# One matmul with an unread result at the positions of the tail that have no dense work

### What does this kernel compute?

```python
    x = L0_attn_x
    xn = _layernorm(x, axis=-1)
    x = x + _L0_attn_ref(xn, L0_attn_W_qkv) + _L0_ffn_ref(xn, L0_ffn_w_gate, L0_ffn_w_up, L0_ffn_w_down)
    xn = _layernorm(x, axis=-1)
    x = x + _L1_attn_ref(xn, L1_attn_Wq, L1_attn_Wk, L1_attn_Wv) + _L1_ffn_ref(xn, L1_ffn_Wq, L1_ffn_routers, L1_ffn_leaf_keys, L1_ffn_leaf_values, L1_ffn_Wout_w, L1_ffn_Wout_b)
    return x
...
        q = q * cos + _rotate_half_interleaved(q) * sin
        k = k * cos + _rotate_half_interleaved(k) * sin
        attn = jnp.einsum('bhnd,bhmd->bhnm', q, k) * scale
        attn = jax.nn.softmax(attn, axis=-1)
        out = jnp.einsum('bhnm,bhmd->bhnd', attn, v)
        return out.transpose(0, 2, 1, 3).reshape(B, N, C)
```

### What was edited?

At each position of the periods without dense work at which one of the batches still has maxima or exponentials to compute (64 positions of period `NBATCH - 1`, 42 of period `NBATCH`), PE issues one more matmul: 128 columns of the resident weight `Wqk` against its 512 columns, into the first of the three banks of the dense work. Nobody reads the result and no semaphore counts it. At the first of these positions PE waits until the last dense result in that bank has been read.

```diff
+            def keep_clock(n):
+
+                for _ in range(n):
+                    nc.tensor.matmul(bank[0][:, :], Wqk[:, 0, 0, 0:P], Wqk[:, 0, 0, :], start=True, stop=True)
+
...
                             if off == OFF_FIN[g]:
                                 turn_out(b, g)
+                    if not has_dense:
+                        if pos == 0 and lo == 0:
+                            wait_for(pe, read[0], NBATCH - 1, FILLS[0], FILLS[0])
+                        if any(0 <= off - OFF_MAX < UNITS or 0 <= off - OFF_EXP < UNITS for b, off, _ in here):
+                            keep_clock(1)
                     for b, _, step, i in steps(chain, p, par, pos, has_dense, lead):
                         dense(b, step, i)
```

### What did one profiled run look like?

One profiled execution on the slowest core, in us unless ns is written; L12 is line 12 of the kernel. 1 busy time (PEld: TensorE's weight loads), 2 busy tenths in 40 slices (PEclk: granted clock), 3 DMA queues, 4 the chain that ended last, 5 costly groups with the idle time before them and its releaser, 6 DMA issues.

```text
span 2185.4 us, 35572 instructions
## 1 busy us (share of the span) xinstructions
PE 1944.0 (89%) x11030; PEld 1266.6 (58%) x11030; DVE 1432.0 (66%) x2458; ACT 1061.4 (49%) x1660; POOL 942.8 (43%) x1022
## 2 busy tenths in 40 slices
PE   4879899999999899998989999998989999998666
PEld 3757575655657565655656565665656566565111
DVE  9546666767766666776766676776667677676342
ACT  2232545545454454545454454545555454545334
POOL 3544344454544435354443535454444535544000
PEclk8979899999999999999999999999999999999567
DMA  3001001010011101011110101011110100110010
GB/s 109 1 17 38 25 34 47 28 38 31 32 35 38 42 31 38 31 35 34 39 36 31 50 23 38 32 35 36 36 45 30 38 30 29 41 39 26 35 35 11
DMA packets 59845, 76.23 MB, mean 35 GB/s; under 512 B 13553, under 2 KB 34032, under 8 KB 59632
## 3 DMA queue, kind: packets, MB, share of 16 engines
q1 hardware_dynamic: 59632, 73.65, 9.8%
HBM read 13.83 MB, written 8.39 MB: 10 GB/s over the span
## 4 chain that ended last, share of the span: by engine, by line
PE 72%; DVE 7%; issue 5%; SPq 3%; ACT 2%; POOL 1%; DMA 0%; DVEq 0%; POOLq 0%; ACTq 0%
PE dense L307 11%; PE pv L734 9%; PE dense L308 8%; PE dense L309 8%; PE max L710 8%; PE exp L721 5%; PE dense L636 5%; PE dense L661 4%; PE dense L666 4%; DVE negm L1169 3%; SPq L440 3%; PE dense L698 3%; PE dense L593 2%; PE pv L749 1%; PE max L742 1%
## 5 line engine op out<-in xcount | busy, mean ns | idle before, releaser
L1169 DVE TENSOR_REDUCE negm<-max 128x2 f32<-128x1024 f32 x512 | 625.9, 1222 | 370.6 <-PE max L710 367.2
L909 ACT ACTIVATE pe_buf<-exp 128x1024 f32<-128x1024 f32 x512 | 523.7, 1023 | 532.9 <-PE exp L721 526.8
L710 PE MATMUL max<-KS,QS 48*128 48x512 f32 x1024 | 263.6, 510 | 72.2 <-DVE negm L1169 48.4
L734 PE MATMUL pv<-pe_buf,V 128*17 128x512 f32 x2048 | 290.4, 641 | 1.3 <-ACT pe_buf L909 1.1
L721 PE MATMUL exp<-QS,KS 50*128 50x512 f32 x1024 | 233.2, 450 | 23.4 <-DMA QS<-nmT 15.3
L710 PEld LDWEIGHTS max<-KS,QS 48*128 48x128 f32 x1024 | 100.0, 192 | 249.1 <-issue 121.0
L1310 POOL TENSOR_TENSOR y<-y,fo 128x256 f32<-128x256 f32 x64 | 46.7, 729 | 354.7 <-DVE fo L1178 353.4
L1217 POOL TENSOR_TENSOR hv<-hv,rcp 128x704 f32<-128x704 f32 x64 | 88.9, 1389 | 235.2 <-DVE rcp L959 235.2
L1221 POOL TENSOR_TENSOR hv<-hv,hc 128x704 f32<-128x704 f32 (+1 forms) x80 | 132.1, 1651 | 126.5 <-DVE hc L968 126.5
L307 PE MATMUL dense<-Wgu,qT 128*128 128x352 f32 x512 | 186.7, 365 | 0.0
L309 PE MATMUL dense<-Wgu,qT 128*128 128x352 f32 x512 | 165.1, 322 | 0.0
(11 more groups left out here) (203 smaller groups left out, 3964.5 us busy)
## 6 DMA issues: line engine op xcount, KB each, us to landing
QS<-parts SPq DMA_DIRECT2D x768, 32.0 KB
KS<-parts SPq DMA_DIRECT2D x768, 32.0 KB
x<-in_L_attn_x SPq DMA_DIRECT2D x16, 512.0 KB, 3.8
out<-y SPq DMA_DIRECT2D x16, 512.0 KB, 3.0
QS<-nmT SPq DMA_DIRECT2D x128, 8.0 KB
y<-in_L_attn_W_qkv SPq DMA_DIRECT2D x1, 768.0 KB, 8.1
pq<-in_L_ffn_w_down SPq DMA_DIRECT2D x1, 704.0 KB, 9.2
parts<-in_L_ffn_w_gate SPq DMA_DIRECT2D x1, 640.0 KB, 5.4
```

What stands on the lines that cost most here:

```text
L710: last = nc.tensor.matmul(MX[:, a, :], QS[r:r + KDATA, j, t * P:(t + 1) * P], KS[r:r + KDATA, j, :], start=True, stop=True)
L734: last = nc.tensor.matmul(PV[q:q + D + 1, :], V1[:, par, m, h, :], pe_buf[:, v % NE, :], start=(m == 0), stop=(m == T - 1))
L909: nc.scalar.activation(pe_buf[:, s:s + 2, :], EX[:, :, :], ACT.Exp, scale=D ** -0.5).then_inc(exp_done, 1)
L1169: nc.vector.tensor_reduce(negm[:, g % 2, t, a:a + 2], MX[:, :, :], AX.X, ALU.max, negate=True)\
```

### What were the times without the change?

| | before |
|---|---|
| median of the runs | 2196.85 us |
| the profiled execution: its own time, its span | 2187.15 us, 2185.4 us |
| PE busy | 1944.0 us (89%) |
| VectorE busy | 1432.0 us (66%) |
| ScalarE busy | 1061.4 us (49%) |
| GpSimd busy | 942.8 us (43%) |
| mean granted clock of TensorE, 600 to 1600 us | 0.96 |
| 2000 to 2050 us: PE busy, granted clock | 36.56 us, 0.67 |
| 2050 to 2100 us: PE busy, granted clock | 32.81 us, 0.61 |
| 2100 to 2150 us: PE busy, granted clock | 30.84 us, 0.76 |
| 2150 to 2186 us: PE busy, granted clock | 20.39 us, 0.60 |

### Did it help?

New time over old: 0.9968, so close to no change.

| | before | after |
|---|---|---|
| median of the runs measured together (7 each) | 2192.71 us (2191.49 to 2198.03) | 2188.33 us (2183.01 to 2188.99) |
| ratio after to before, 95% interval | | 0.9968 (0.9955 to 0.9981) |
| the profiled execution | 2187.15 us | 2186.03 us |

The kernel is a little faster: by 0.32% (7.0 us) by the ratio over all runs, by 4.4 us (0.20%) by the two medians, which still lies inside the interval. The two profiled executions differ by only 1.1 us.

The account below looks back on a forecast made before the run. The tail was taken as bound by PE's low clock and SyncE's transfers: gains up to 16 us and perhaps 5 us, half lost, against 13 us of cost, a third hidden, net about -3 us: 2193 us, between 2179 and 2209 us.

Parts of the forecast that it names:

- That the clock is low in the tail, and that more work raises it: Last 170 us or so: clock 0.50 between 2020 and 2030 us though 83% busy; 106 added matmuls should keep it higher.
- That the clock still falls in each wait for a transfer: Tail: no product runs during a transfer wait, so the clock falls there; half of the gain counted lost.
- Where the gain lies: Whole tail: about 33 us of PE pieces on the chain at the lower clock give back up to 16 us.
- this limit: Chain from 1985 us on: 27.8% is SyncE issuing transfers of the stacks, which no PE clock shortens.
- What a product costs: Each added 512-column matmul: 0.47 us at the higher clock, 0.9 us at the lower; 50 to 95 us of PE work.
- The last head group: Last head group, end of the tail: perhaps 5 us more gained from the higher clock.
- both gains (16 and 5 us): Higher clock: up to 16 us back on the tail's chain, perhaps 5 us more in the last head group.
- 13 us of cost: Tail outside the transfers' stretches: about 64 products, 0.2 us of each not hidden; a third of this counted hidden elsewhere.
- The way in which the prediction saw the kernel get slower: Tail: clock stays low after each transfer wait, products take 0.9 us, some 15 us added, about 2211 us; slower 0.26.

### Why was the prediction right, and where its sum was not?

**The main cause.** The change is worth 0.32% (ratio 0.9968, 0.9955 to 0.9981) because the unread products keep the granted clock of TensorE at 1.00 for most of the last period of the kernel, where, but for one transfer, TensorE, ScalarE and VectorE only wait for each other. In the last group of heads, the last 25 us or so, the mean clock was 0.92 where the kernel before had 0.50, and that group took 21.0 us instead of 25.0; in the 40 us ahead of it the clock was 0.88, where the kernel before had 0.81 in one profile and 0.54 in another. Two profiles of the kernel before, of executions of 2187.15 and 2199.41 us, took 168.8 and 177.1 us from the last dense product to the last addition; with the products it was 167.6 us. Against the slower of the two 8.9 of 9.5 us were won in the last 70 us; against the mean of the two (173.0 us) the tail is 5.4 us shorter, between the 4.4 us by which the medians differ and the 7.0 us of the ratio. With the 42 products of the last period alone the ratio was 0.9976 (0.9963 to 0.9989), which cannot be told from the whole gain. With all 106 products cut to 8 columns, which leaves order and waits alone and takes the work away, the clock stayed low and the kernel became slower (ratio 1.0025).

**That the clock is low in the tail, and that more work raises it: right.** The prediction started from a stretch of the tail in which TensorE was busy 8.33 of 10 us at a granted clock of 0.50. With the products that stretch (2020 to 2030 us) had 0.80, and the next ten microseconds 1.00 instead of 0.50.

**That the clock still falls in each wait for a transfer: right.** No product is issued while TensorE waits, in order, for the stacked maxima. After the wait of 7.1 us that ended at 2120.0 us the clock was 0.50 until 2129.8 us, with TensorE busy 9.59 of 9.80 us. The Trainium skill says the same of waits for transfers ("TensorE: Matmul & The Clock Gate", section "HAM oscillation — how this bites in real kernels": a wait for a transfer that is too long lets the clock fall, and the next block of matmuls starts cold); this trace agrees, with 7.1 us of waiting and 0.50 behind it. What the prediction did not have: in the period before the last the clock also fell without such a wait, to 0.50 from 2085.4 to 2095 us with TensorE busy 9.20 of 9.60 us, after waits of at most 1.41 us for VectorE and ScalarE.

**Where the gain lies: wrong in part.** The prediction counted about 33 us of TensorE's work on the chain of the whole tail, gave back up to 16 us of it and wrote off half. In the period before the last nothing came back that the profiles show: from the last dense product to the landing of the second group's maxima there were 106.7 to 106.8 us in three profiles with the products there and 106.1 to 108.3 us in four without. SyncE issues its small transfers one after the other there, 48 of them from 2028.5 to 2064.9 us at mostly 0.67 us each, and a faster TensorE merely waited longer for them: 9.79 us instead of 6.27 us for the first group's keys. The prediction named this limit and did not carry it through to the sum.

**What a product costs: sized too high.** The prediction took 0.47 us at the high clock and 0.9 us at the low one, from the mean duration of one dense matmul. On the chain two products took 0.67 us and 1.15 us, that is 0.33 and 0.58 us each. The listed durations of these matmuls overlap their neighbours (505 ns is the mean of the 106, and pairs start 0.33 us apart at the high clock), so they are too long as a price. What shows of a product is less still: at the high clock the cycle of two exponential pairs in the last head group would be 3.24 us without products by an estimate (two of the 1.62 us between exp pairs that the first profile of the kernel before shows at that clock ahead of the last group) and was 3.69 us with four, 0.11 us each where the prediction had 0.2.

**The last head group: right, but not by its own products.** The prediction gave it 5 us; it took 21.0 us instead of 25.0, so 4.0 were won. Products in that group alone brought nothing (ratio 0.9994, 0.9981 to 1.0008): they began after the wait, at 0.50, and the clock rose only 13 us later. With products before the group as well, the clock was low for 3.1 us there (2160.7 to 2163.8 us). Products before the group but not in it left it at 24.5 us, and the 42 of the last period alone, with 10 us at 0.50 behind the wait, at 23.3 us. By these profiles, one of each kernel, it takes both.

**The stretch ahead of it: missed.** From the landing of the second group's maxima to that of the last group's the products look like a loss of 2 us if they are held against the first profile (39.8 against 37.7 us), and like a gain of 4.8 us against the second (44.6 us). The first profile was of an execution of 2187.15 us, faster than all three timed runs that stood beside it (2192.71 to 2198.03 us); the clock had happened to rise by itself near 2130 us. The second profile is no more the usual one: 7 of 52 runs of the kernel took longer than its 2199.41 us. Two more profiles, of the kernels with products in the last group alone and in the period before the last alone, have no product in the last period ahead of the last group, and in the first of these two the clock rose by itself as well. In these four profiles the stretch took 37.7, 39.4, 44.6 and 45.7 us at a mean clock of 0.81, 0.72, 0.54 and 0.54 (mean 41.9 us), against 39.3 to 39.9 us at 0.85 to 0.88 in three profiles with products. So the time of this stretch goes with the clock; the products make sure of a high one that the kernel otherwise has in some executions only, and cost about 2 us against the luckiest of these. The step that failed is that the rows of one execution were taken for the usual state of the kernel. The same profile misled the first explanation after the result, that everything was won in the last head group, and the run with products there alone refuted it. For the start of a kernel the Trainium skill says something of the kind ("TensorE: Matmul & The Clock Gate", section "What's actually happening": it calls the number of matmuls that run before the clock first rises run-variable). Of the tail the two profiles of the kernel before show the like, with 1.00 in one and 0.67 in the other between 2140 and 2150 us.

**The total.** Net 3 us were forecast from 2196.85 us, that is 2193 us within 2179 to 2209; 2188.33 us were measured, 4.4 us less than the median beside it (2192.71 us). The sum does not give the 3 us exactly: half of both gains (16 and 5 us) against two thirds of 13 us of cost is 1.8 us, and 4.3 us if the 5 us are kept whole. The total came out near in part by luck, because errors had opposite signs: a gain in the period before the last that the profiles do not show made it too good, a price too high and a gain in the last period that the first profile hid made it too bad. The way in which the prediction saw the kernel get slower, the clock staying low after each wait, about 2211 us and so outside its own range, happened behind the last two waits for maxima only for 9.8 and 3.1 us, and a product then cost 0.58 us on the chain instead of the 0.9 us assumed.

**What stays open.** Whether the 64 products of the period before the last bring anything of their own: alone they gave a ratio of 0.9985 (0.9968 to 1.0003), with runs from 2183.88 to 2201.04 us. The two fastest of those 12 had a mean clock of 0.941, the two slowest 0.929, so a part of its executions may have entered the last period with a better clock; none of the fast ones was profiled. Whether anything is won ahead of the tail: the last dense product ended at 2010.4, 2011.2 and 2013.2 us in the three profiles of kernels with these 64 products and at 2013.1 to 2018.5 us in the other five, with one profile of each kernel and from more than one chip; no product runs before that point, so this may be chance. Why the clock rises in one execution without help and not in another was not settled either.

### What carries over to other kernels?

Before a gain of clock is counted, look at what ends the stretch: in front of a queue of transfers a faster TensorE only waits longer, and the gain is real where nothing but the engines' own hand-overs is left up to the end. Work that was put in to hold the clock paid here when it stood before the last gap as well as behind it, and when it was real work: products of 8 columns cost their weight loads and raised nothing. Where the clock is in question, compare the profiled execution's own time with the timed runs first; if it lies outside them, one more profile of the unchanged kernel is worth more than any sum from the first, and two profiles are still only two executions.

### What did the runs show of the hardware that was not expected?

- After a wait for a transfer the clock could stay at 0.50 through 9.8 us in which TensorE was busy 98% of the time (2120.0 to 2129.8 us, kernel after), and through 13 us with 12.98 us busy (2163 to 2176 us) when products stood in the last group alone; elsewhere in the kernel after it was back at 1.00 after 3.1 us. Why it rose sooner at one place than at another was not settled.
- The product of 8 columns took TensorE about 0.26 us at 0.50 (two in 0.52 us on the chain) against 0.58 us for 512 columns: columns fell to a sixty-fourth, the time only to less than half, with a weight load of 0.33 us (median) for each.
- The same kernel on the same inputs took 8.3 us more in its tail in one profile than in another (177.1 against 168.8 us). Of these, 6.9 us lie between the last two transfers of maxima, where the mean granted clock was 0.54 in one and 0.81 in the other.
